# One decoder layer on eight cores: chunk 1's features made at the prologue's end, the context loads later in the queue

## The chip, the cores and the metric

The kernel runs on all eight NeuronCores of one Trainium2 chip. Each core computes one of the eight sequences of the batch with the same program and the same weights, and no core waits for another. The time is the device time of the slowest core, in microseconds (us). Engines are named as in the profile: PE (TensorE), DVE (VectorE), ACT (ScalarE), POOL (GpSimd) and SP (SyncE, which here only issues DMAs).

## The reference, cut to what matters

For each sequence of 512 tokens and 256 channels (float32) three blocks are added to the residual stream: an attention with a local window and a feature-map far field, a gated cross attention (mLSTM) on a second input, the context, and eight experts with sigmoid gates.

```
x = x + attention(layernorm(x))        # 16 heads of 16
x = x + mlstm(layernorm(x), ctx, ctx)  # 4 heads of 64, causal, gates from x and ctx
x = x + experts(layernorm(x))          # 8 experts, 256 -> 1024 -> 256

# attention, per head: q', k' are 24 positive random features of q, k
q' = exp(proj(q) - diag - rowmax) + 1e-4 ;  k' = exp(proj(k) - diag - max) + 1e-4
local  = softmax over the last 128 keys of q.k * scale (with the far mass in its norm)
far    = q' . cumsum(k' v) - (q'.k' inside the window)
out    = local + far, both under one normaliser
```

## The kernel before, in words

A sequence is cut into four chunks of 128 tokens, numbered 0 to 3. The prologue (up to about 46 us) normalises x, projects queries, keys and values, splits queries and keys into a high and a low float32r part, and writes them to `qk_dram`; SP reads them back as stacked rows, so that one product of a stack of 80 rows gives a score at full precision. These are the **score rows** (`load_dots(c, half)`, line 524, six DMAs of 64 KB). The features are treated alike: PE turns a chunk's q' and k' (`turn_features`, line 1521), ACT writes the high part (`features_high`), DVE the low part (`features_low`), both into the one buffer `fhl`, SP stores it to `f_dram` (`store_features`, line 537, four DMAs of 256 KB), and reads it back as the **feature rows** (`load_features`, line 544, twelve DMAs of 96 KB a chunk).

The attention loop takes chunk c in steps of two heads (pair u). A step of PE is: local scores of chunk c+1 (`scores`, a constant mask product of line 1549 and two products of line 1554), feature scores of chunk c (`feature_scores`, line 1565), the transposes of the probabilities of two steps ago (line 1575) and every other step their product with the values (line 1586). DVE takes row maxima of the scores (line 1135) and weighs the feature scores, ACT exponentiates (line 829), POOL adds. In steps 8 and 9 of a chunk the next chunk's first two pairs begin; so pair 0 of "scores of chunk 2, feature scores of chunk 1" runs at the end of chunk 0.

Every engine works in program order, and so does SP's DMA queue: a wait at the head of an engine holds all that is behind it. Eight PSUM banks are handed round by semaphores: `begin(name)` waits until the previous user of its bank is evacuated and then emits the **fillers** of the table `FILLERS`, products of constants (line 1476) that nobody reads. The context is used twice. `ctx_t` (512 KB, in the buffer `sqt`) is transposed by PE in four pieces at the steps of chunk 0 in `CTX_STEPS`, through bank E; ACT copies each piece out (line 843) at the start of its following step. `ctx_in` (four DMAs of 128 KB) is not read before the mLSTM (line 1685). Bank E is also used, in step 6 of chunk 0, by the key sums of chunk 1 (`sum_features`, line 1540).

From about 178 us on the experts' products fill PE until the end.

Of the kernel before, what the change touches and what calls it, by code (L numbers as in the profile page):

```python
# [13 lines left out]
P = 128  # L14
L = 512
D = 256
NT = L // P
# [7 lines left out]
HP = H // 2  # L25
QROWS = 80
FROWS = 3 * M
NH = 4
XD = D // NH
# [12 lines left out]
PIECES = 4  # L42
PCOLS = KC * HID // 2

CTX_STEPS = (0, 1, 4, 5)
STEPS = HP + 3
AHEAD = 2
LN2_STEP = 6
# [50 lines left out]
def prologue_groups():  # L99

    g = []

    def x1T(t):
        g.append((("x1T", t), "A%d" % (t % 2)))

    def queries_keys(t):
        g.append((("qk", t), ("B0", "B1", "B0", "C0")[t]))

    def qkT(t):
        g.append((("qkT", t), "DE"[t % 2]))  # L110

    def features(t):
        g.append((("xdq", t), ("A0", "A1", "C0", "C1")[t]))
        g.append((("xdk", t), "B%d" % (t != 2)))

    def values(t):
        g.append((("v", t), ("A0", "A1", "C0", "C1")[t]))

    def scores(*pairs):
        g.extend((("s", 0, u), "B%d" % (u % 2)) for u in pairs)  # L120

    g.extend([(("bias", 0), "D"), (("bias", 1), "E")])
    x1T(0), x1T(1), queries_keys(0), queries_keys(1), x1T(2), qkT(0), x1T(3), queries_keys(2), qkT(1), queries_keys(3)
    features(0), qkT(2), features(1), qkT(3), features(2), features(3)
    scores(0)
    g.append((("mkT",), "D"))
    values(0)
    g.append((("mkB",), "D"))
    scores(1)
    g.extend([(("qfT", 0), "E"), (("kfT", 0), "D")])  # L130
    scores(2, 3)
    values(1)
    scores(4, 5)
    values(2), values(3)
    scores(6, 7)
    g.append((("u", 0), "A0"))
    return g


# [7 lines left out]
def attention_groups():  # L147


    g = []  # L150
    for c in range(NT):
        last = c == NT - 1
        for s in range(STEPS):
# [16 lines left out]
                g.append((("st", c), "E"))  # L170
            if c == 0 and s in CTX_STEPS:
                g.append((("cxT", CTX_STEPS.index(s)), "E"))
            if c == 0 and s == AHEAD:
                g.extend([(("qfT", 1), "D"), (("kfT", 1), "E")])
            if s >= HP:
                g.extend(((("qfT", "kfT")[w], d), "E") for d, w in features_of_step(c, s))
            if s == 4 and c:
# [11 lines left out]

def features_of_step(c, s):  # L190

    if c == 0 and s in (AHEAD, AHEAD + 1):
        return [(1, s - AHEAD)]
    return [(c + 2, s - HP)] if s >= HP and s < HP + 2 and c + 2 < NT else []


# [27 lines left out]
def late_groups():  # L224
# [3 lines left out]
    for n, (u, j) in enumerate(FFN_STEPS):  # L228
# [3 lines left out]
        if j == 0:  # L232
# [9 lines left out]

FILLERS = {("x1T", 0): 5, ("sg", 0, 0): 10, ("sg", 1, 0): 20, ("sg", 2, 0): 6, ("sg", NT - 1, HP - 1): 6, ("pT", NT - 1, HP - 1): 8,
           ("x2T", NT - 2): 16, ("x2T", NT - 1): 16, ("x3T", 0): 28, ("rowT", 1): 13, ("x3T", 2): 13}

CONSTS_READY = 8
# [2 lines left out]
def decoder_kernel(nc, x, ctx, wqkv, bqkv, proj, wo, bo, igk, igb, fgk, fgb, onw, wg, bg, w1, b1, w2, b2, out):  # L251
# [4 lines left out]
    with ExitStack() as stack:  # L256
# [258 lines left out]
        def _(sp):  # L515
# [61 lines left out]
                    load_dots(0, 0)  # L577
                    load_dots(0, 1)

            sp.wait_ge(sq_read, NT)  # L580
            sp.dma_start(ctx_t, ctx[0, :, :].rearrange("(t p) d -> p t d", p=P)).then_inc(ctxt_loaded, 16)
            store_features(0)
            load_dots(1, 0)
            load_features(0, 0)
            load_features(0, 1)
            load_dots(1, 1)
            for t in range(NT):
                src = ctx[0, t * P:(t + 1) * P, :].rearrange("p (h d) -> p h d", h=NH)
                sp.dma_start(ctx_in[:, t, :, 0:XD], src).then_inc(ctx_loaded, 16)
            store_features(1)  # L590
            for c in range(NT - 1):
                if c + 2 < NT:
                    load_dots(c + 2, 0)
                load_features(c + 1, 0)
                if c + 2 < NT:
                    load_dots(c + 2, 1)
                load_features(c + 1, 1)
                if c + 2 < NT:
                    store_features(c + 2)
                if c == 1:  # L600

                    load_weights(0, 0)
                    load_weights(0, 1)

# [168 lines left out]
        def _(act):  # L773
# [59 lines left out]
            def scale_exp(c):  # L833
                act.wait_ge(t_ready, c + 1)
                nc.scalar.activation(e1[:, :], tt[:, :], ACT.Exp).then_inc(e1_ready, 1)
# [117 lines left out]
            scores_exp(0, 6)  # L953
            scores_exp(0, 7)
            scale_exp(0)
            for c in range(NT):
                last = c == NT - 1
                for s in range(STEPS):
# [59 lines left out]
        def _(dve):  # L1018
# [389 lines left out]
            scale_exponents(0)  # L1408
            denominator(0)
            scales(0)  # L1410
            for c in range(NT):
                last = c == NT - 1
                for s in range(HP):
# [45 lines left out]
        def _(pe):  # L1459
# [83 lines left out]
                    end(ins, "u", c)  # L1543

            def scores(c, u):
                if u % (H // 4) == 0:
                    pe.wait_ge(qs_loaded[u // (H // 4)], 96 * (c + 1))
                dst = begin("s", c, u)
                nc.tensor.matmul(dst[:, :], identr[:, :],  # L1549
                                 maskr[:, c % 2:c % 2 + 4, :].rearrange("p i n -> p (i n)"),  # L1550
                                 start=True, stop=False, skip_group_check=True)
# [292 lines left out]
            scores(0, 7)  # L1844
            pe.wait_ge(masks_ready, 1)
            sum_features(0, [0])
            def all_scores(c, s):
                for d, u in scores_of_step(c, s):
                    if d + 1 < NT:
                        scores(d + 1, u)  # L1850
                    feature_scores(d, u)


            for c in range(NT):
                last = c == NT - 1
                for s in range(STEPS):
# [15 lines left out]
                    if s == AHEAD and c >= 2:  # L1872
                        far_queries(c)
                    if c == 0 and s in CTX_STEPS:
                        if s == 0:
                            pe.wait_ge(ctxt_loaded, 16)
                        turn("cxT", CTX_STEPS.index(s), ctx_t[:, CTX_STEPS.index(s), :])
                    if c == 0 and s == AHEAD:
                        turn_features(1, 0)
                        turn_features(1, 1)  # L1880
                    if s >= HP:
                        for d, w in features_of_step(c, s):
                            turn_features(d, w)
# [58 lines left out]
```

## Time and profile before

Three timed runs gave 392.43, 393.85 and 423.17 us, median 393.85 us. The profiled execution:

| what | value |
|---|---|
| time of the profiled execution | 392.64 us |
| span of its slowest core (core 5), the one shown everywhere below | 390.9 us |
| what lies around the span | 1.7 us |
| spans of the eight cores | 388.0 to 390.9 us |
| PE busy | 355.7 us, 91% |
| DVE, ACT, POOL busy | 227.7, 202.6, 100.2 us |
| chain that ended last | PE 70%, DVE 12%, ACT 5%, SP's queue 3%, POOL 3%, DMA 3% |
| moved by DMA | 34.86 MB |
| clock PE was granted, mean | 0.964 |

The page cuts the span into 40 slices of 9.8 us. PE is busy nine tenths or more from slice 18 on, and seven to nine tenths before; the DMA engines are busy eight or nine tenths from slice 3 to slice 8, about 30 to 80 us, and two to five tenths in most slices after. "PEclk" is below 9 tenths in slices 3 to 8 and then only once. All that the change touches before the experts lies in these early slices, between 30 and 130 us. A row of a timeline gives the start, the length, the engine, the line of the kernel, the tiles and, in brackets, how long the engine was idle before and what released it.

### The profile page before, as it was taken

How to read it: one execution, taken by the hardware profiler on the slowest of the kernel's cores; microseconds unless marked ns; L12 is line 12 of the kernel's file. 1: busy time of each engine (PE TensorE's matmuls, PEld its weight loads, DVE VectorE, ACT ScalarE, POOL GpSimd, SP SyncE). 2: the span in 40 equal slices, each digit the busy share in tenths (PEclk: the TensorE clock that was granted, in tenths of full speed). 3: DMA queues.
4: the chain of work that ended last, by engine and by line, in shares of the span. 5: the costliest groups of instructions: out<-in, count | busy, mean ns of one | idle time of the engine just before them, and what ended most of it. 6: DMA issues, size and time to landing. Idle time of an engine off the chain costs nothing.

```text
span 390.9 us, 6460 instructions; the slowest of 8 cores (388.0 to 390.9 us)
## 1 busy us (share of the span) xinstructions
PE 355.7 (91%) x2353; PEld 303.3 (78%) x2353; DVE 227.7 (58%) x493; ACT 202.6 (52%) x451; POOL 100.2 (26%) x141
## 2 busy tenths in 40 slices
PE   6987588869889879988999999999999999999995
PEld 4476366757676657877999889989899898988985
DVE  5488845366596693687466544564644626464423
ACT  4315556256575355314834436765666656566442
POOL 8742822025264344753721000000000000000000
PEclk9998986878999999998999999999999999999999
DMA  6368998974495411221210001543140423300001
GB/s 138 77 156 179 185 141 172 126 155 104 103 181 144 120 57 54 79 85 54 56 54 3 2 0 55 151 120 107 53 151 15 137 80 107 109 1 2 1 2 54
DMA packets 48210, 34.86 MB, mean 89 GB/s; under 512 B 7721, under 2 KB 45873, under 8 KB 48178
## 3 DMA queue, kind: packets, MB, share of 16 engines
q1 hardware_dynamic: 47344, 33.39, 36.8%
q10 hardware_dynamic: 834, 1.05, 1.0%
q8 instruction: 19, 0.31, 0.3%
q14 instruction: 13, 0.11, 0.1%
HBM read 27.61 MB, written 6.82 MB: 88 GB/s over the span
## 4 chain that ended last, share of the span: by engine, by line
PE 70%; DVE 12%; ACT 5%; SPq 3%; POOL 3%; issue 3%; DMA 3%; POOLq 0%; DVEq 0%
PE bankA L1774 10%; PE bankB L1794 7%; PE bankB L1774 6%; PE bankC L1794 6%; PE bankC L1774 6%; PE bankE L1794 4%; PE bankD L1794 4%; PE bankC L1575 3%; PE bankB L1498 2%; SPq L533 2%; ACT E L829 2%; PE bankD L1685 2%; PE bankB L1476 2%; PE bankE L1540 2%; PE bankD L1586 1%
## 5 line engine op out<-in xcount | busy, mean ns | idle before, releaser
L1448 DVE TENSOR_TENSOR hidr<-kf,hidr 128x512 fp32r<-128x512 f32 x64 | 44.8, 700 | 86.9 <-ACT kf L1004 86.8
L756 POOL TENSOR_TENSOR E<-E,GP 128x512 f32<-128x512 f32 (+1 forms) x32 | 37.3, 1170 | 61.8 <-DVE GP L1160 61.5
L1774 PE MATMUL bankA<-qkhl,split 128*128 128x512 f32 (+1 forms) x192 | 44.0, 367 | 0.0
L1002 ACT ACTIVATE hidr<-bankA,b1p 128x512 fp32r<-128x512 f32 (+1 forms) x32 | 20.3, 635 | 37.3 <-PE bankA L1774 37.3
L1774 PEld LDWEIGHTS bankA<-qkhl,split 128*128 128x128 f32 x192 | 31.3, 189 | 4.9 <-issue 0.3
L1794 PEld LDWEIGHTS bankB<-split,hidr 128*128 128x128 f32 x240 | 32.0, 189 | 3.4 <-DVE hidr L1448 1.4
L1794 PE MATMUL bankB<-split,hidr 128*128 128x256 f32 x240 | 33.9, 282 | 0.7 <-DVE hidr L1448 0.7
L1794 PE MATMUL bankC<-split,hidr 128*128 128x256 f32 x240 | 33.9, 282 | 0.0
L974 ACT ACTIVATE GP<-bankC 128x512 f32<-128x512 f32 (+1 forms) x32 | 17.5, 546 | 26.8 <-PE bankC L1575 26.5
L1794 PEld LDWEIGHTS bankC<-split,hidr 128*128 128x128 f32 x240 | 31.0, 191 | 0.1
L1774 PE MATMUL bankB<-qkhl,split 128*128 128x256 f32 (+1 forms) x144 | 29.2, 346 | 1.1 <-DVE qkhl L1290 1.1
L1774 PE MATMUL bankC<-qkhl,split 128*128 128x256 f32 (+1 forms) x144 | 28.6, 340 | 0.0
L1160 DVE SCALAR_TENSOR_TENSOR GP<-bankB,aa,win 128x256 f32<-128x256 f32 (+1 forms) x64 | 25.4, 442 | 4.3 <-PE bankB L1565 4.3
L1002 ACT ACTIVATE hidr<-bankC,b1p 128x256 fp32r<-128x256 f32 (+1 forms) x24 | 14.0, 584 | 26.4 <-PE bankC L1774 26.4
L829 ACT ACTIVATE E<-bankA,nmx 128x256 f32<-128x256 f32 x48 | 22.3, 474 | 6.6 <-DVE nmx L1135 6.6
L1774 PEld LDWEIGHTS bankB<-qkhl,split 128*128 128x128 f32 x144 | 22.0, 193 | 4.4 <-issue 2.0
L1774 PEld LDWEIGHTS bankC<-qkhl,split 128*128 128x128 f32 x144 | 21.5, 189 | 2.6 <-issue 0.3
L1002 ACT ACTIVATE hidr<-bankB,b1p 128x256 fp32r<-128x256 f32 (+1 forms) x24 | 13.9, 580 | 16.7 <-PE bankB L1774 16.7
L1794 PEld LDWEIGHTS bankD<-split,hidr 128*128 128x128 f32 x144 | 20.1, 189 | 2.6 <-DVE hidr L1448 0.6
L1549 PE MATMUL bankA<-maskr,identr 128*128 128x512 f32 x24 | 14.6, 607 | 7.7 <-DMA split<-qk_dram 6.3
L1135 DVE TENSOR_REDUCE nmx<-bankA 128x2 f32<-128x512 f32 x24 | 16.4, 685 | 8.7 <-PE bankA L1554 8.2
L1794 PE MATMUL bankE<-split,hidr 128*128 128x256 f32 x144 | 21.2, 283 | 0.0
(320 smaller groups left out, 746.3 us busy)
## 6 DMA issues: line engine op xcount, KB each, us to landing
wraw<-in_w SPq DMA_DIRECT2D x16, 512.0 KB, 3.8
split<-f_dram SPq DMA_DIRECT2D x48, 96.0 KB
f_dram<-split SPq DMA_DIRECT2D x16, 256.0 KB, 4.3
qk_tm<-in_w SPq DMA_DIRECT2D x8, 512.0 KB, 3.7
wqkv_sb<-in_w SPq DMA_DIRECT2D x8, 512.0 KB, 4.3
split<-qk_dram SPq DMA_DIRECT2D x48, 64.0 KB, 3.6
qk_dram<-qkhl SPq DMA_DIRECT2D x2, 512.0 KB, 4.8
qk_dram<-qkhl_late SPq DMA_DIRECT2D x2, 512.0 KB, 6.6
```

Source lines behind the costliest of these rows:

```text
L533: sp.dma_start(dst[DH * r:DH * r + DH, :, :].bitcast(F32), qk_dram[c, s, j + half, :, :].rearrange("(h d) n -> d h n", d=DH))\
L756: nc.gpsimd.tensor_tensor(e, e, GW[:, u % 2, :, 0:slots(c), :], ALU.add).then_inc(p_ready, 1)
L829: ins = nc.scalar.activation(E2[c % 2][:, h, 0:slots(c), :], src[:, 0:slots(c), :], ACT.Exp, bias=nmx[:, h:h + 1], accum_out=sume[:, h:h + 1])
L974: nc.scalar.activation(PT[:, s % 2, :, 0:a, :], src, ACT.Copy).then_inc(evac_of("pT", c, s - 2), 1)
L1002: nc.scalar.activation(hidr[:, n % RING, 0, i * w:(i + 1) * w], bank("up", n)[:, i * w:(i + 1) * w], ACT.Relu, bias=b1p[:, e, k:k + 1])
L1135: nc.vector.tensor_reduce(nmx[:, 2 * u:2 * u + 2], src, AX.X, ALU.max, negate=True).then_inc(nmx_ready, 1)
L1160: ins = nc.vector.scalar_tensor_tensor(GW[:, u % 2, i, 0:slots(c), :], src[:, 0:slots(c), :], aa[:, h:h + 1], win[:, c % 2:c % 2 + slots(c ...
L1448: nc.vector.tensor_tensor(hidr[:, n % RING, 1, :], hid[:, n % RING, :], hidr[:, n % RING, 0, :].bitcast(F32), ALU.subtract).then_inc(hid_s ...
L1549: nc.tensor.matmul(dst[:, :], identr[:, :], maskr[:, c % 2:c % 2 + 4, :].rearrange("p i n -> p (i n)"), start=True, stop=False, skip_group ...
L1575: ins = nc.tensor.transpose(dst[:, o:o + P], E2[c % 2][:, 2 * u + i, k, :], ident[:, :])
L1774: ins = nc.tensor.matmul(dst[:, o:o + chunks * P], w1p[e % 2][w][:, c, k * P:(k + 1) * P], x3[s][:, c, tokens], start=m == 0, stop=m == le ...
L1794: ins = nc.tensor.matmul(dst, hidr[:, n % RING, s, o + t * P:o + (t + 1) * P], w2p[e % 2][w][:, k, :], start=k == 0 and m == 0 and t % 2 = ...
```

## The change

Four things are changed.

1. The turning and splitting of chunk 1's features moves from steps 2 and 3 of chunk 0 to the end of the prologue, on PE, ACT and DVE.
2. SP's queue is reordered: the load of `ctx_t` moves from behind the stores of queries and keys to behind `store_features(1)`, and the four loads of `ctx_in` from ahead of `store_features(1)` to behind `store_features(3)`, ahead of the first expert weights.
3. The context's transposes move from steps 0, 1, 4, 5 to steps 3, 4, 5, 6 of chunk 0.
4. In `scores` the bank is taken, and its fillers are emitted, ahead of the wait for the score rows; eight fillers each are added ahead of the scores of chunks 1 and 2, and those ahead of the feature scores of chunk 1 fall from 20 to 6.

```diff
--- before.py
+++ after.py
@@ -42,7 +42,7 @@
 PIECES = 4
 PCOLS = KC * HID // 2
 
-CTX_STEPS = (0, 1, 4, 5)
+CTX_STEPS = (3, 4, 5, 6)
 STEPS = HP + 3
 AHEAD = 2
 LN2_STEP = 6
@@ -134,6 +134,7 @@
     values(2), values(3)
     scores(6, 7)
     g.append((("u", 0), "A0"))
+    g.extend([(("qfT", 1), "D"), (("kfT", 1), "E")])
     return g
 
 
@@ -170,8 +171,6 @@
                 g.append((("st", c), "E"))
             if c == 0 and s in CTX_STEPS:
                 g.append((("cxT", CTX_STEPS.index(s)), "E"))
-            if c == 0 and s == AHEAD:
-                g.extend([(("qfT", 1), "D"), (("kfT", 1), "E")])
             if s >= HP:
                 g.extend(((("qfT", "kfT")[w], d), "E") for d, w in features_of_step(c, s))
             if s == 4 and c:
@@ -189,8 +188,6 @@
 
 def features_of_step(c, s):
 
-    if c == 0 and s in (AHEAD, AHEAD + 1):
-        return [(1, s - AHEAD)]
     return [(c + 2, s - HP)] if s >= HP and s < HP + 2 and c + 2 < NT else []
 
 
@@ -242,7 +239,7 @@
 
 
 
-FILLERS = {("x1T", 0): 5, ("sg", 0, 0): 10, ("sg", 1, 0): 20, ("sg", 2, 0): 6, ("sg", NT - 1, HP - 1): 6, ("pT", NT - 1, HP - 1): 8,
+FILLERS = {("x1T", 0): 5, ("s", 1, 0): 8, ("sg", 0, 0): 10, ("s", 2, 0): 8, ("sg", 1, 0): 6, ("sg", 2, 0): 6, ("sg", NT - 1, HP - 1): 6, ("pT", NT - 1, HP - 1): 8,
            ("x2T", NT - 2): 16, ("x2T", NT - 1): 16, ("x3T", 0): 28, ("rowT", 1): 13, ("x3T", 2): 13}
 
 CONSTS_READY = 8
@@ -577,17 +574,14 @@
                     load_dots(0, 0)
                     load_dots(0, 1)
 
-            sp.wait_ge(sq_read, NT)
-            sp.dma_start(ctx_t, ctx[0, :, :].rearrange("(t p) d -> p t d", p=P)).then_inc(ctxt_loaded, 16)
             store_features(0)
             load_dots(1, 0)
             load_features(0, 0)
             load_features(0, 1)
             load_dots(1, 1)
-            for t in range(NT):
-                src = ctx[0, t * P:(t + 1) * P, :].rearrange("p (h d) -> p h d", h=NH)
-                sp.dma_start(ctx_in[:, t, :, 0:XD], src).then_inc(ctx_loaded, 16)
             store_features(1)
+            sp.wait_ge(sq_read, NT)
+            sp.dma_start(ctx_t, ctx[0, :, :].rearrange("(t p) d -> p t d", p=P)).then_inc(ctxt_loaded, 16)
             for c in range(NT - 1):
                 if c + 2 < NT:
                     load_dots(c + 2, 0)
@@ -599,6 +593,9 @@
                     store_features(c + 2)
                 if c == 1:
 
+                    for t in range(NT):
+                        src = ctx[0, t * P:(t + 1) * P, :].rearrange("p (h d) -> p h d", h=NH)
+                        sp.dma_start(ctx_in[:, t, :, 0:XD], src).then_inc(ctx_loaded, 16)
                     load_weights(0, 0)
                     load_weights(0, 1)
 
@@ -953,6 +950,8 @@
             scores_exp(0, 6)
             scores_exp(0, 7)
             scale_exp(0)
+            features_high(1, 0)
+            features_high(1, 1)
             for c in range(NT):
                 last = c == NT - 1
                 for s in range(STEPS):
@@ -1408,6 +1407,8 @@
             scale_exponents(0)
             denominator(0)
             scales(0)
+            features_low(1, 0)
+            features_low(1, 1)
             for c in range(NT):
                 last = c == NT - 1
                 for s in range(HP):
@@ -1543,9 +1544,9 @@
                     end(ins, "u", c)
 
             def scores(c, u):
+                dst = begin("s", c, u)
                 if u % (H // 4) == 0:
                     pe.wait_ge(qs_loaded[u // (H // 4)], 96 * (c + 1))
-                dst = begin("s", c, u)
                 nc.tensor.matmul(dst[:, :], identr[:, :],
                                  maskr[:, c % 2:c % 2 + 4, :].rearrange("p i n -> p (i n)"),
                                  start=True, stop=False, skip_group_check=True)
@@ -1844,6 +1845,8 @@
             scores(0, 7)
             pe.wait_ge(masks_ready, 1)
             sum_features(0, [0])
+            turn_features(1, 0)
+            turn_features(1, 1)
             def all_scores(c, s):
                 for d, u in scores_of_step(c, s):
                     if d + 1 < NT:
@@ -1872,12 +1875,9 @@
                     if s == AHEAD and c >= 2:
                         far_queries(c)
                     if c == 0 and s in CTX_STEPS:
-                        if s == 0:
+                        if s == CTX_STEPS[0]:
                             pe.wait_ge(ctxt_loaded, 16)
                         turn("cxT", CTX_STEPS.index(s), ctx_t[:, CTX_STEPS.index(s), :])
-                    if c == 0 and s == AHEAD:
-                        turn_features(1, 0)
-                        turn_features(1, 1)
                     if s >= HP:
                         for d, w in features_of_step(c, s):
                             turn_features(d, w)
```

Line numbers of the changed kernel differ by one to three from those of before. On PE, from the prologue's end into step 0 of chunk 0 (bank A takes the scores, bank B the feature scores; `wraw` holds q', `kf` k', `sqt` the context). Before:

```order
L1540 MATMUL bankA<-kf,wdT 128x512 [waits evac_A0,masks_ready]
L1549 MATMUL bankA<-maskr,identr 128x512 [waits evac_A0,qs_loaded0]
L1554 MATMUL bankA<-split,split_0 128x256 x2
L1476 MATMUL bankB<-maskr,identr 128x384 [waits evac_B0]
L1476 MATMUL bankB<-maskr,identr 128x384 x9
L1565 MATMUL bankB<-split,split_1 128x128 [waits fs_loaded0]
L1565 MATMUL bankB<-split,split_1 128x128
L1487 MATMUL bankE<-ident,sqt 128x128 [waits evac_E,ctxt_loaded]
L1487 MATMUL bankE<-ident,sqt 128x128
```

Now:

```order
L1541 MATMUL bankA<-kf,wdT 128x512 [waits evac_A0,masks_ready]
L1532 MATMUL bankD<-ident,wraw 128x128 [waits evac_D,qf_ready]
L1532 MATMUL bankD<-ident,wraw 128x128 x3
L1532 MATMUL bankE<-ident,kf 128x128 [waits evac_E,kf_ready]
L1532 MATMUL bankE<-ident,kf 128x128 x3
L1477 MATMUL bankA<-maskr,identr 128x384 [waits evac_A0]
L1477 MATMUL bankA<-maskr,identr 128x384 x7
L1550 MATMUL bankA<-maskr,identr 128x512 [waits qs_loaded0]
L1555 MATMUL bankA<-split,split_0 128x256 x2
L1477 MATMUL bankB<-maskr,identr 128x384 [waits evac_B0]
L1477 MATMUL bankB<-maskr,identr 128x384 x9
L1566 MATMUL bankB<-split,split_1 128x128 [waits fs_loaded0]
```

The two turns of the features (wraw and kf into D and E) stand ahead of chunk 1's scores, the wait for the score rows (qs_loaded0) stands behind eight fillers, and the context's transpose is gone from step 0.

On PE, step 6 of chunk 0 from the product with the values on (bank C takes transposed probabilities, bank E first a piece of the context, then the key sums). Before:

```order
L1586 MATMUL bankD<-GP,v_tm 32x128 [waits evac_C1,evac_C0]
L1586 MATMUL bankD<-GP,v_tm 32x128 x3
L1575 MATMUL bankC<-ident,E 128x128 [waits p_ready,evac_C0]
L1575 MATMUL bankC<-ident,E 128x128
L1540 MATMUL bankE<-kf,wpT 128x512 [waits evac_E]
L1549 MATMUL bankA<-maskr,identr 128x512 [waits evac_A1]
L1554 MATMUL bankA<-split,split_0 128x256 x2
```

Now:

```order
L1587 MATMUL bankD<-GP,v_tm 32x128 [waits evac_C1,evac_C0]
L1587 MATMUL bankD<-GP,v_tm 32x128 x3
L1576 MATMUL bankC<-ident,E 128x128 [waits p_ready,evac_C0]
L1576 MATMUL bankC<-ident,E 128x128
L1488 MATMUL bankE<-ident,sqt 128x128 [waits evac_E]
L1488 MATMUL bankE<-ident,sqt 128x128
L1541 MATMUL bankE<-kf,wpT 128x512 [waits evac_E]
L1550 MATMUL bankA<-maskr,identr 128x512 [waits evac_A1]
```

The last piece of the context now stands in the step of the key sums, in the same bank E, so that the key sums wait for ACT's copy of that piece.

On SP's queue, from the second half of chunk 0's feature rows on. Before:

```order
L552 DMA split_1<-f_dram 24x8x128 x3
L552 DMA split<-f_dram 24x8x128 x3
L533 DMA split_0<-qk_dram 16x8x128 x3
L533 DMA split<-qk_dram 16x8x128 x3
L589 DMA ctx_in<-in_ctx 128x4x64 x4
L541 DMA f_dram<-split_2 128x4x128 x4
L533 DMA split_0<-qk_dram 16x8x128 x3
L533 DMA split<-qk_dram 16x8x128 x3
```

Now:

```order
L549 DMA split_1<-f_dram 24x8x128 x3
L549 DMA split<-f_dram 24x8x128 x3
L530 DMA split_0<-qk_dram 16x8x128 x3
L530 DMA split<-qk_dram 16x8x128 x3
L538 DMA f_dram<-split_2 128x4x128 x4
L584 DMA sqt<-in_ctx 128x4x256
L530 DMA split_0<-qk_dram 16x8x128 x3
L530 DMA split<-qk_dram 16x8x128 x3
```

`ctx_in` left this place, the store of chunk 1's features (f_dram) follows the score rows at once, and the context `sqt` stands between it and the score rows of chunk 2.

## Rows read from the trace of the kernel before

**Rows 1.** SP's timeline: start, length of issuing, line, tiles, count, up to 111 us.

```profile
30.59 2.21 SPq L581 DMA_DIRECT2D sqt<-in_ctx  x1
...
53.21 5.50 SPq L589 DMA_DIRECT2D ctx_in<-in_ctx  x4
61.46 2.30 SPq L541 DMA_DIRECT2D f_dram<-split  x4
63.86 3.53 SPq L533 DMA_DIRECT2D split<-qk_dram  x6
...
107.58 2.34 SPq L541 DMA_DIRECT2D f_dram<-split  x4
...
110.87 0.73 SPq L522 DMA_DIRECT2D wqkv_sb<-in_w  x1
```

**Rows 2.** PE's timeline, chunk 0 and its end.

```profile
48.27 0.50 PE L1549 MATMUL bankA<-maskr,identr 128*128 128x512 f32 x1 [2.18 <-DMA split<-qk_dram]
...
52.36 0.51 PE L1565 MATMUL bankB<-split,split 72*128 72x128 f32 x2 [0.35 <-DMA split<-f_dram]
...
55.19 0.60 PE L1531 MATMUL bankD<-ident,wraw 128*128 128x128 f32 x4
...
60.17 0.79 PE L1549 MATMUL bankA<-maskr,identr 128*128 128x512 f32 x1 [2.44 <-DMA split<-qk_dram]
...
67.16 1.02 PE L1540 MATMUL bankE<-kf,wpT 128*128 128x512 f32 x2
...
70.21 0.44 PE L1575 MATMUL bankC<-ident,E 128*128 128x128 f32 x2
72.31 0.50 PE L1549 MATMUL bankA<-maskr,identr 128*128 128x512 f32 x1 [1.66 <-DMA split<-qk_dram]
...
72.88 5.23 PE L1476 MATMUL bankB<-maskr,identr 128*128 128x384 f32 x20
77.95 0.40 PE L1565 MATMUL bankB<-split,split 72*128 72x256 f32 x2
```

**Rows 3.** The chain of waits, around the first feature rows: start, length, what.

```profile
46.95 5.36 DMA split<-f_dram
```

**Rows 4.** DVE's timeline: the prologue's end, and the second split of chunk 1's features.

```profile
48.84 0.20 DVE L1151 TENSOR_TENSOR aa<-gps,sume 128x16 f32<-128x16 f32 x1
...
60.74 0.69 DVE L1122 TENSOR_TENSOR split<-bankE,split 128x512 fp32r<-128x512 f32 x1 [1.06 <-ACT split L815]
```

**Rows 5.** Issues of the page: size of one, median us to landing.

```profile
f_dram<-split SPq DMA_DIRECT2D x16, 256.0 KB, 4.3
...
sqt<-in_ctx SPq DMA_DIRECT2D x1, 512.0 KB, 7.9
ctx_in<-in_ctx SPq DMA_DIRECT2D x4, 128.0 KB, 5.8
```

**Rows 6.** Windows: length, busy of each engine, PE's clock, DMA share, GB/s.

```profile
53.20:62.00 8.80, 5.71 (x42) 4.64 (x40) 5.80 (x14) 6.02 (x20) 2.90 (x4) 0.85 1.01 117
54.00:56.00 2.00, 1.76 (x13) 1.48 (x13) 1.86 (x6) 1.63 (x6) 1.11 (x2) 1.00 1.31 86
61.50:66.00 4.50, 4.50 (x24) 3.42 (x25) 2.35 (x6) 2.93 (x11) 1.13 (x2) 0.50 0.90 188
83.00:88.00 5.00, 3.83 (x18) 3.40 (x17) 4.46 (x11) 2.96 (x11) 2.96 (x3) 0.53 0.91 207
...
107.60:123.00 15.40, 14.20 (x115) 11.43 (x116) 12.24 (x28) 9.84 (x34) 8.95 (x7) 1.00 0.87 176
```

**Rows 7.** ACT's timeline in steps 6 and 7 of chunk 0.

```profile
66.18 0.76 ACT L843 ACTIVATE cxT<-bankE 64x256 f32<-64x256 f32 x2
...
68.44 0.21 ACT L829 ACTIVATION_READ_ACCUMULATOR E<-bankA,nmx 128x1 f32 x1
```

**Rows 8.** PE's timeline at the ends of chunks 1 and 2.

```profile
101.67 1.23 PE L1476 MATMUL bankB<-maskr,identr 128*128 128x384 f32 x6
...
125.94 0.48 PE L1565 MATMUL bankB<-split,split 72*128 72x256 f32 x2
```

**Rows 9.** SP's timeline from 113 to 119.5 us: the first half of chunk 3's feature rows.

```profile
113.17 3.82 SPq L552 DMA_DIRECT2D split<-f_dram  x6
```

## The prediction

> **What bounds the kernel now.** The chain that ended last is 70% PE; from about 178 us on it is PE alone. The change works before that, so what counts is how much earlier or later PE passes 130 us. I read SP's queue first. It issues the context tile at 30.59 us, the four context loads from 53.21 us for 5.50 us, and only at 61.46 us the store of chunk 1's features [rows 1]; the score rows of chunk 2 follow at 63.86 us. Then PE's row of chunk 0 [rows 2]: it stands still for 2.18 us before 48.27, for 2.44 us before 60.17 and for 1.66 us before 72.31, each time for score rows on their way, and then runs 20 fillers (5.23 us) before the first feature score of chunk 1 at 77.95 us. So this stretch is set by transfers, and the fillers fill a wait for feature rows. The store is late because its second split ends on DVE only at 61.43 us [rows 4], behind turns that sit in steps 2 and 3. From 77.95 us on the order of work is the same in both kernels, so I measure the change by when that product comes, and then look at chunk 3.
>
> **Features of chunk 1 in the prologue.** PE's two turns (0.60 us for the first [rows 2], the second alike) fall into the 2.18 us in which PE waits before 48.27 us. DVE's scales end at 49.04 us [rows 4]; two splits of 0.69 us end at about 50.4 us, before SP ends the score rows at 53.17 us. The maxima behind them slip by 1.4 us, which the wait until 52.36 us for the first feature rows [rows 2] hides. Cost nothing; if that cover were gone, 1.4 us. The store is then issued at 53.2 instead of 61.46 us: 8.3 us earlier for everything behind it in the queue.
>
> **The context tile behind the store.** Its transposes now begin in step 3, so PE, in order, waits there for the tile before it may take step 4. When does it land? From 53.2 to 62.0 us DMA moved 8.80 us x 117 GB/s = 1.03 MB [rows 6]. Of this 0.52 MB were the four context loads of 128 KB [rows 5], which are gone, so 0.51 MB of rows were outstanding at 53.2. Behind them come now four stores of 256 KB (1.05 MB) and the tile (0.52 MB) [rows 5]: 2.08 MB. At the 188 and 207 GB/s of the windows in which a store led the traffic [rows 6] this takes 10.0 to 11.1 us, so it lands at 63.2 to 64.3. A second view: score rows issued right behind a store reached PE at 72.31 us, 10.8 us after that store's first issue at 61.46 [rows 1, 2]; 53.2 + 10.8 = 64.0, and 2.6 us more, 66.6, if the 0.51 MB come first at about 200 GB/s. Least is 60.2, when PE would go on anyway for its score rows (60.17). I take **64.0**. The new wait costs 3.8 us at this point. What stands behind it in PE's order are steps 4 to 7, and behind those the whole of chunk 1.
>
> **Steps 4 to 7.** Before, they took from 60.17 to 70.65 us (70.21 + 0.44), 10.5 us [rows 2]. They now hold two more pieces of the context, some 0.25 us each on PE: 0.5 us. And one new wait: the key sums of chunk 1 need bank E, which ACT frees when it copies the last piece, now behind the exponentials of step 6. Those ended at 68.65 us and a copy takes 0.76 us [rows 7], 69.4 us, where the key sums began at 67.16 [rows 2]: up to 2.2 us. Less than that if ACT has caught up during PE's long wait, at least nothing; ACT waited little in these steps, so I take 1.5 us, nearer the upper end. So PE is ready for chunk 2's scores at 64.0 + 10.5 + 0.5 + 1.5 = 76.5 us. By then their rows (0.39 MB, right behind the tile) and the first half of the feature rows (0.59 MB) have landed, at the same rates at about 66 and 69 us: both waits are gone.
>
> **Fillers.** Eight before the scores and six after, at 1.06 us for six at full clock (101.67 to 102.73) [rows 8]: 1.4 and 1.1 us. With rows present they stand on the path. The scores take 0.57 us (72.31 to 72.88). The first feature score comes at 76.5 + 1.4 + 0.6 + 1.1 = 79.5 us against 77.95: **1.5 us later**. With the ends of both waits: from 3.8 us earlier (60.2, no bank wait) to 4.8 us later (66.6, 2.2 us).
>
> **The context loads ahead of chunk 3's feature rows.** The four loads now stand behind the store at 107.58 us. Issuing them took 5.50 us, and the two weights ended at 111.60 [rows 1], so the rows of chunk 3, issued from 113.17 us [rows 9], start at about 111.6 + 5.5 = 117.1, 3.9 us later. They were issued by 117.0 and such rows landed 5.36 us behind the last issue [rows 3, 9]: about 122.4 us, while PE needs them at 125.94 [rows 8]. Slack 3.6 us, so 0.3 us by issuing. By traffic: 0.52 MB at the lowest rate, 86 GB/s while these loads ran [rows 6], takes 6.1 us, 2.5 us over the slack. I take 0.7 us between 0 and 2.5, near the issuing row, since the DMA share of 0.87 from 107.6 to 123 us [rows 6] leaves room. The weights behind are needed much later.
>
> While the loads of 256-byte pieces ran, DMA moved 86 GB/s at its highest share, 1.31, against 188 with a store [rows 6]. The Trainium skill (DMA: Bandwidth & Descriptors, Specifications) puts the least transfer for line rate at 512 B and says that smaller ones are read, modified and written; the trace agrees. By that rule the loads would cost as much as a store of twice the bytes, an estimated 5.1 us at 207 GB/s, 1.5 us over the slack instead of 0.7, and the time 0.8 us more; it also speaks for taking them out of 53 us, where they crowd rows that PE waits for.
>
> **Sum.** 392.64 us, the profiled execution's own time, + 1.5 + 0.7 = **394.8 us**. That execution is 1.2 us under the median of 393.85. Ends: 392.64 - 3.8 = 388.8, and 392.64 + 4.8 + 2.5 = 399.9. A measurement of this kernel can tell about 2% from no change, 7.9 us, and none of these reaches that.
>
> **Rivals.**
> *The tile comes in time.* If it lands by 60.2 us, nothing holds PE in step 3, the chain of store and rows is 8 us shorter, and only PE's own order is left: 60.2 + 10.5 + 0.5 + 0 to 1.5 + 3.1 = 74.3 to 75.8 us for the first feature score, 3.7 to 2.2 us earlier; the time 389 to 391. For it: a store's first 8 us of head start, and that the removed loads were the slowest traffic. Against: by then only the outstanding 0.51 MB can have passed at these rates, and 1.57 MB stand behind it. Chance 0.25.
> *It cancels.* PE's clock was 0.50 over 61.5 to 66 us [rows 6]; with fillers ahead of the waits it may be full in steps 4 to 7, 1.5 to 2 us less, which takes back the loss: 392 to 393.5. Against: the wait in step 3 has no fillers and grows. Also here belongs that the earlier store changes nothing because PE's order decides. Chance 0.12.
> *Slower beyond 2%.* The tile holds PE much longer. At the mean rate of 53.2 to 62.0 us, 117 GB/s, the 2.08 MB take 17.8 us: landing at 71.0, 7.0 us later than I say, the first feature score at 86.5, and the time 401.8 us. It decides from a landing at about 69.7 us on (400.5). For it: that is the rate this very stretch had. Against: the slow loads are gone from it. Chance 0.05.
> The forecast has 0.58, with a range of its own from 392 to 399.
>
> **How the numbers follow.** The likeliest time is 394.8 us. The range takes in the time at which the tile comes early and stops short of the two far ends: 389.5 to 398.8 us. Faster by over 2% (below 384.8) would need more than any case gives: 0.02. Slower by over 2%: the last rival, 0.05. Within: 0.93.
>
> **What would show it.** The store of chunk 1's features at about 53 us on SP's queue, the tile behind it. On PE a wait of 4 to 6 us before the first transpose of the context (line 1488, bank E), released by the DMA of sqt, and step 4 at about 64 us: if that row stands at 60 us, the first rival holds; at 70, the last. No wait for DMA before chunk 2's scores and before the first feature score, at about 79.5 us. A wait on ACT's copy before the key sums in step 6. Before chunk 3's first feature score (line 1566) a wait for f_dram of under 1 us, or of more if the loads crowd it. I would be wrong if the transfers of different kinds do not queue behind each other, or if chunk 1 takes back the shift by itself.

## The result and the profile after

The changed kernel takes **404.21 us** (median of 4 runs, 403.65 to 405.03) against 393.36 us of the kernel before in the same session: a ratio of 1.028 with an interval of [1.0251, 1.031], slower by 10.9 us. The forecast was 394.8 us, within 2%, and the range ended at 398.8. Ratios leave out runs in which one die was disturbed, medians keep them and would move by at most 0.5 us without them, and of two experiments whose profiled run was such a one no row is shown.

The profiled execution took 403.68 us. Its spans by core (span, mean granted clock):

```profile
core 0: 392.6 us, clock 0.965
core 1: 396.6 us, clock 0.944
core 2: 401.9 us, clock 0.941
...
core 6: 394.4 us, clock 0.960
```

Before, all eight cores lay between 388.0 and 390.9 us. Now they differ by 9.3 us, and the slowest sets the time. So two cores are read here, the slowest (2) and the fastest (0). PE's timeline of core 2 (start, length, line, tiles, shape, count, idle time before it and what ended it):

```profile
51.59 0.44 PE L1566 MATMUL bankB<-split,split 72*128 72x128 f32 x2 [1.38 <-DMA split<-f_dram]
...
68.24 0.69 PE L1488 MATMUL bankE<-ident,sqt 128*128 128x128 f32 x2 [11.86 <-DMA sqt<-in_ctx]
68.58 0.78 PE L1550 MATMUL bankA<-maskr,identr 128*128 128x512 f32 x1
...
77.85 1.72 PE L1541 MATMUL bankE<-kf,wpT 128*128 128x512 f32 x2 [1.81 <-ACT cxT L840]
...
82.83 1.66 PE L1477 MATMUL bankA<-maskr,identr 128*128 128x384 f32 x8
84.33 0.39 PE L1550 MATMUL bankA<-maskr,identr 128*128 128x512 f32 x1
84.56 0.40 PE L1555 MATMUL bankA<-split,split 80*128 80x256 f32 x2
84.80 1.22 PE L1477 MATMUL bankB<-maskr,identr 128*128 128x384 f32 x6
85.86 0.40 PE L1566 MATMUL bankB<-split,split 72*128 72x256 f32 x2
...
110.94 0.40 PE L1566 MATMUL bankB<-split,split 72*128 72x256 f32 x2
...
137.54 0.48 PE L1566 MATMUL bankB<-split,split 72*128 72x256 f32 x2
```

The last three rows of line 1566 are the first feature scores of chunks 1, 2 and 3.

And of core 0, the tile, the key sums and the first feature score of chunk 1:

```profile
64.37 0.69 PE L1488 MATMUL bankE<-ident,sqt 128*128 128x128 f32 x2 [9.72 <-DMA sqt<-in_ctx]
...
73.40 1.13 PE L1541 MATMUL bankE<-kf,wpT 128*128 128x512 f32 x2 [1.52 <-ACT cxT L840]
...
79.77 0.40 PE L1566 MATMUL bankB<-split,split 72*128 72x256 f32 x2
```

The waits for score rows ahead of step 4 and of chunk 2's scores [rows 2] are gone, and no wait for feature rows has come in place of the fillers ahead of chunk 1's first feature score; instead PE stands for 11.86 us in step 3 for the context tile, and for 1.81 us before the key sums. Core 0 passes the first feature score of chunk 1 at 79.77 us, the forecast's 79.5; core 2 passes it at 85.86. SP's queue on core 2, which answers to [rows 1]:

```profile
52.03 5.55 SPq L538 DMA_DIRECT2D f_dram<-split  x4
57.63 1.08 SPq L584 DMA_DIRECT2D sqt<-in_ctx  x1
58.81 3.38 SPq L530 DMA_DIRECT2D split<-qk_dram  x6
62.29 5.82 SPq L549 DMA_DIRECT2D split<-f_dram  x6
...
118.12 3.12 SPq L598 DMA_DIRECT2D ctx_in<-in_ctx  x4
```

The store starts at 52.03 us, but issuing its four pieces takes 5.55 us instead of 2.30. That the rows ahead of it, still on their way, hold the issuing up is likely, and not shown. The chain that ended last runs through the tile:

```profile
57.63 10.56 DMA sqt<-in_ctx
```

Last, windows of core 2 (length, busy time of PE, its weight loads, DVE, ACT and POOL, granted clock, DMA share, GB/s): until the tile lands, steps 4 to 7, and a stretch of chunk 2.

```profile
52.00:68.20 16.20, 3.83 (x20) 2.89 (x18) 4.06 (x11) 3.50 (x14) 2.90 (x4) 0.57 1.06 171
68.20:83.10 14.90, 13.05 (x68) 9.23 (x69) 5.69 (x15) 7.96 (x29) 2.90 (x4) 0.66 0.22 46
116.00:126.00 10.00, 10.00 (x51) 9.47 (x54) 7.22 (x16) 4.98 (x18) 4.89 (x4) 0.50 0.81 222
```

The same for core 0, the first two to its own landing and steps, the third at the same place in chunk 2:

```profile
52.00:64.30 12.30, 2.10 (x14) 1.47 (x12) 3.24 (x9) 3.54 (x14) 2.81 (x4) 0.73 1.11 209
64.40:77.00 12.60, 10.34 (x67) 7.17 (x68) 5.53 (x15) 7.97 (x29) 2.58 (x4) 0.86 0.35 59
110.00:120.00 10.00, 8.79 (x75) 7.44 (x74) 8.93 (x20) 7.79 (x28) 6.71 (x6) 1.00 0.93 233
```

Core 2 moved 2.77 MB (16.2 x 171) before its tile was there, core 0 2.57 MB; steps 4 to 7 had a clock of 0.66 and 0.86, of the two levels 1.2 and 2.4 GHz; and core 2 ran ten microseconds of chunk 2 at 0.50, core 0 at 1.00 as the kernel before did [rows 6].

### The profile page after: what moved, and what is told of

Its sections match the earlier page's. It is cut to its first block, busy times and chain, and to the rows that moved or that the text cites. A ratio compares the mean times of both kernels' runs of the same rounds, so it can differ in the third digit from the quotient of the medians.

```text
span 401.9 us, 6462 instructions; the slowest of 8 cores (392.6 to 401.9 us)
## 1 busy us (share of the span) xinstructions
PE 359.3 (89%) x2355; PEld 306.5 (76%) x2355; DVE 227.8 (57%) x493; ACT 202.3 (50%) x451; POOL 100.0 (25%) x141
## 4 chain that ended last, share of the span: by engine, by line
PE 71%; DVE 11%; SPq 4%; ACT 4%; issue 3%; POOL 3%; DMA 3%; POOLq 0%; DVEq 0%
PE bankA L1775 10%; PE bankB L1795 7%; PE bankC L1795 6%; PE bankC L1775 6%; PE bankB L1775 6%; PE bankE L1795 4%; PE bankD L1795 4%; PE bankC L1576 3%; DMA sqt<-in_ctx 3%; PE bankE L1541 2%; PE bankB L1499 2%; SPq L538 2%; PE bankD L1587 2%; PE bankD L1686 2%; PE bankB L1566 2%
## 5 line engine op out<-in xcount | busy, mean ns | idle before, releaser
L1576 PE MATMUL bankC<-ident,E 128*128 128x128 f32 x112 | 21.0, 311 | 1.1 <-POOL E L753 1.1
```

The lines of the kernel that those rows point to most:

```text
L1576: ins = nc.tensor.transpose(dst[:, o:o + P], E2[c % 2][:, 2 * u + i, k, :], ident[:, :])
```

## The experiments

The kernel before measured 393.67, 393.71 and 393.32 us in the three sessions; gains and losses in us are medians against it.

**1. The tile early, all else changed.** Its load goes back ahead of `store_features(0)`.

```diff
+            sp.wait_ge(sq_read, NT)
+            sp.dma_start(ctx_t, ...).then_inc(ctxt_loaded, 16)
             store_features(0)
...
             store_features(1)
-            sp.wait_ge(sq_read, NT)
-            sp.dma_start(ctx_t, ...).then_inc(ctxt_loaded, 16)
```

> The changed kernel with one load put back: the context tile is issued ahead of the store of chunk 0's features, as before. Theory 1, the loss is PE's wait for the tile in step 3 (9 to 12 us in the trace) and what it leaves behind: the wait is gone, step 4 begins with its score rows at about 59 us, the first feature score of chunk 1 comes at 74 to 77 us instead of 85.9, and the time is 388 to 392 us. Rival, the loss sits in the other edits (fewer fillers and a clock that falls around 110 us, the key sums behind ACT in bank E, the context loads ahead of chunk 3's rows): the wait goes, but the time stays above 396 us.

Measured: 396.02 us, ratio 1.0073 [1.0045, 1.0101]; 2.4 us slower than before. The tile's place is worth 8.5 of the 10.9 us. What is left is no wait for the tile. PE on core 5:

```profile
60.18 0.77 PE L1550 MATMUL bankA<-maskr,identr 128*128 128x512 f32 x1 [4.08 <-DMA split<-qk_dram]
...
69.13 2.08 PE L1541 MATMUL bankE<-kf,wpT 128*128 128x512 f32 x2 [1.71 <-ACT cxT L840]
```

The wait for bank E is still there. Ahead of step 4 PE waits 4.08 us for score rows, with less to do before it: the context's pieces no longer stand in steps 0 and 1. Against experiment 2 that wait costs nothing: step 4 begins at 58.9 us in the mean of the eight cores, and at 59.1 there, where those pieces are back in steps 0 and 1.

**2. The tile early and the context's steps as before.** Experiment 1 with one line more.

```diff
-CTX_STEPS = (3, 4, 5, 6)
+CTX_STEPS = (0, 1, 4, 5)
```

> As the kernel with the tile's load put back, and the four pieces of the context transposed in steps 0, 1, 4, 5 again. Theory: the key sums no longer wait for ACT in bank E (1.8 us in the trace of the changed kernel), so 1 to 2 us less than with steps 3 to 6: 387 to 391 us. Rival, transfers set that place again once the tile is early (feature rows of chunk 1 land at about 68 to 72 us): no difference beyond 0.5 us.

Measured: 391.86 us, ratio 0.9952 [0.992, 0.9985]; 1.8 us faster than before. The steps 3 to 6 thus cost another 4.2 us (396.02 - 391.86). In the mean of the eight cores step 4 and what follows, up to chunk 1's first feature score, take 13.8 us here and 17.2 in experiment 1: of these 3.5 us, 2.2 lie ahead of the key sums, where the piece and the wait for bank E are, and 1.3 behind them, with a cause that is not shown. The key sums of core 5, now without a wait:

```profile
66.26 1.91 PE L1541 MATMUL bankE<-kf,wpT 128*128 128x512 f32 x2
```

**3. Fillers in the wait for the tile.** The wait moves into `turn`, behind `begin`, with 32 fillers ahead of it.

```diff
+            ("cxT", 0): 32 in FILLERS
-                        if s == CTX_STEPS[0]:
-                            pe.wait_ge(ctxt_loaded, 16)
-                        turn("cxT", ..., ctx_t[:, ...])
+                        turn("cxT", ..., ctx_t[:, ...],
+                             (ctxt_loaded, 16) if s == CTX_STEPS[0] else None)
```

> The changed kernel with 32 more fillers between the taking of bank E and the wait for the tile in step 3, so PE works while it waits. The tile lands as late as before (61 to 68 us on the eight cores). Theory, part of the loss is the clock that the standstill takes down (steps 4 to 7 took 13.5 to 17 us where the forecast had 12.5): the clock is full at step 4 on most cores, steps 4 to 7 take about 11 us, and the time falls by 2 to 4 us to 400 to 402. Rival, the clock costs little there because ACT sets these steps: 403 to 405 us.

Measured: ratio 1.024 [1.0191, 1.029]; the interval overlaps that of the change. On core 2 the tile came as late as before, at the end of 8 us of fillers and 3.51 us of waiting, and steps 4 to 7 ran at a clock of 0.88 instead of 0.66:

```profile
57.17 7.95 PE L1477 MATMUL bankE<-maskr,identr 128*128 128x384 f32 x32
68.63 0.68 PE L1488 MATMUL bankE<-ident,sqt 128*128 128x128 f32 x2 [3.51 <-DMA sqt<-in_ctx]
...
84.01 0.41 PE L1566 MATMUL bankB<-split,split 72*128 72x256 f32 x2
```

```profile
68.60:82.50 13.90, 11.53 (x75) 8.39 (x76) 6.69 (x19) 8.35 (x30) 2.91 (x4) 0.88 0.27 58
```

From the tile to the first feature score it took 15.4 us, not 17.6. So the half clock behind the standstill is worth about 2 us on this core. In the mean of the eight cores this stretch took 15.6 instead of 16.8 us, 1.2 us less, and two cores still needed over 17. The time lies where the rival had it. Two things stand against a gain: the tile landed later in this execution, at 66.4 us in the mean instead of 64.2, although SP's queue is the same, and five cores still ran some 10 us of chunk 2 at half clock.

**4. The tile late, alone.** The kernel before, with the tile's load behind `store_features(1)`, `CTX_STEPS` (3, 4, 5, 6) and the wait in step 3; features, context loads and fillers untouched.

> The kernel before with one thing changed: the tile's load behind the store of chunk 1's features and its transposes in steps 3 to 6; features, context loads and fillers as before. Theory 1: the store is issued at 61 us, the tile lands at 68 to 72 us, PE waits for it in step 3, and the time is 402 to 408 us, as slow as the whole change or slower. Rival, the tile's wait is harmless by itself and needs the other edits: under 397 us.

Measured: 406.33 us, ratio 1.0315 [1.028, 1.0351]; 12.7 us slower, 11.0 to 13.8 by the interval. Experiments 1 and 2 together give 8.5 and 4.2 for the same two edits; that they agree to a tenth is chance. The loss is the tile's place and the context's steps.

**5. The features alone.** The kernel before with `features_high`, `features_low` and `turn_features` of chunk 1 in the prologue, and nothing else.

> The kernel before with one part of the change alone: chunk 1's features are turned and split in the prologue; tile, context loads, fillers and the context's steps stay as they were. Theory A (the moved features free the queue: the store goes out earlier, and its rows no longer hold PE before the first feature score): with 20 fillers still there, about 1 to 3 us less than the kernel before, 391 to 393 beside 393.7. Theory B (the gain of 1.8 us with the tile put back comes from the fillers and the later context loads, and the store waits behind the context loads as before): no difference, 393 to 394.5, the store issued at about 58 us. If the turns or splits in the prologue have a price, over 395.

Measured: 390.26 us, ratio 0.9917 [0.9887, 0.9946]; 3.5 us faster, more than theory A said. SP on core 1: the store follows the context loads without a pause, 4.4 us earlier than in [rows 1].

```profile
52.68 4.33 SPq L586 DMA_DIRECT2D ctx_in<-in_ctx  x4
57.06 2.88 SPq L538 DMA_DIRECT2D f_dram<-split  x4
```

**6 and 7. Fillers without late loads, and late loads without the new fillers.** Experiment 2 with the context loads at their old place (6), or with the old fillers and the old order in `scores` (7).

> The kernel of the second experiment (all of the change but the tile and the context's steps), with the four context loads back at their old place ahead of the store. Theory A (it is the place of the context loads that brings the store to 52 us): the store at about 57.5 us, the feature rows later, a wait of 1 to 3 us before chunk 1's first feature score, 393 to 395. Theory B (the 20 fillers were longer than the wait that they filled): the time stays at 391 to 392.5, since 14 fillers (some 3.4 us at full clock) are gone and the wait takes their place only in part.

> The kernel of the second experiment with the old 20 fillers before chunk 1's first feature score, none before the scores. Theory A (with the rows there, the fillers stand on PE's path): 22 fillers become 20, all of them on the path, so within 1 us of the second experiment's 391.9, in either direction. Theory B (the eight before the scores keep the clock up): a third or more of the cores run chunk 1 at half clock for longer, 393 to 395.

Measured: 392.28 us, ratio 0.997 [0.9939, 1.0001], and 391.9 us, ratio 0.9954 [0.9926, 0.9983]. In time, 6 came out as theory B said and 7 as theory A. Neither adds to the gain of the features; both intervals overlap that of experiment 5, so a small loss from either isn't shown. In 6 the feature rows are late, as theory A said, here on core 0 by 0.67 us:

```profile
71.48 0.51 PE L1565 MATMUL bankB<-split,split 72*128 72x256 f32 x2 [0.67 <-DMA split<-f_dram]
```

**8. Idle time filled at the starts of chunks 1 and 2.** Experiment 2; in `turn_features` `begin` goes ahead of the wait.

```diff
+            ("kfT", 2): 4, ("kfT", 3): 4 in FILLERS
```

> The kernel of the second experiment with four fillers in each of the two waits for key features at the start of chunks 1 and 2 (0.8 and 1.1 us of idle PE there, released by DVE). Theory A (the half clock of some 10 us in chunk 2, which three of eight cores showed and which costs such a core 3.3 us, follows the idle time at that chunk's start): no core at half clock between 100 and 130 us, the slowest core's span from 390 down to about 386.5, the time 388 to 389.5. Theory B (what brings the half clock lies elsewhere): the same number of cores show it, 391 to 393, at most 0.5 us more for the fillers that outlast the wait.

Measured: 391.67 us, ratio 0.996 [0.993, 0.9991], the same as experiment 2. The clock did what theory A said: no core was at half clock between 100 and 130 us. Core 5 of experiment 2, then core 1 here:

```profile
104.00:114.00 10.00, 9.95 (x43) 9.49 (x43) 7.21 (x17) 4.70 (x17) 4.62 (x4) 0.50 0.75 198
```

```profile
103.00:113.00 10.00, 8.70 (x74) 7.42 (x74) 9.39 (x22) 7.02 (x26) 6.39 (x5) 1.00 0.94 188
```

But the time was not: four fillers outlast the wait that they fill, and from chunk 2's to chunk 3's first feature score the cores take 23.9 to 24.2 us instead of 23.2. And other stretches set the slowest core: cores 4 and 5 (389.1 and 389.4 us) ran at half clock from about 54 to 70 us, core 1 (389.6 us) from 143 to 150.

**9. The tile in pieces.** The change with four loads of 128 KB and a semaphore for each; PE waits in each step for its own.

> The changed kernel with the context tile loaded in four pieces of 128 KB, one semaphore each; PE waits in each of steps 3 to 6 for its own piece. Theory A (the tile lands late because of what the queue holds ahead of it): the first piece lands hardly earlier than the tile did, by at most a quarter of 0.52 MB at some 190 GB/s, 2 us; 402 to 404. Theory B (the tile itself takes long, since it shares the engines with the rows issued behind it): on the slow cores, where 10.6 us pass from its issue to its landing, the first piece is there 4 us or more before the last; PE waits until about 63 to 64 us instead of 68; 397 to 400.

Measured: 400.74 us, ratio 1.0187 [1.0157, 1.0216], 3.4 us better than the change, between the two theories. Core 1, SP's issue and PE's first piece:

```profile
59.52 2.44 SPq L585 DMA_DIRECT2D sqt<-in_ctx  x4
```

```profile
64.83 0.69 PE L1489 MATMUL bankE<-ident,sqt 128*128 128x128 f32 x2 [7.26 <-DMA sqt<-in_ctx]
```

The first piece is there 4.4 to 6.0 us after the issue on the eight cores; the whole tile took 6.4 to 10.6. PE waited for none of the other three.

**10. The tile ahead of the store.** The change with the tile's load one place earlier, ahead of `store_features(1)`.

> The changed kernel with the tile's load one place earlier, ahead of the store of chunk 1's features instead of behind it; PE's order is that of the change. Theory A (four stores of 256 KB ahead of the tile are what makes it late): it is issued at about 52.5 us and lands at 55 to 59, before PE wants it (about 60 us, since the score rows of chunk 1's second half end there); the time is that of the kernel with the early tile, 396, or up to 1 us more for the later store. Theory B (the feature rows of chunk 0, still outstanding at 52 us, are what holds it): it lands at 62 us or later, 399 to 402.

Measured: 397.07 us, ratio 1.0096 [1.007, 1.0123], near theory A. Core 3:

```profile
52.59 0.43 SPq L583 DMA_DIRECT2D sqt<-in_ctx  x1
```

```profile
59.95 0.69 PE L1488 MATMUL bankE<-ident,sqt 128*128 128x128 f32 x2 [4.38 <-DMA sqt<-in_ctx]
```

One place in the queue is worth 7.1 us, and the tiles of all cores land within 58.5 to 60.6 us. Still the tile needs 7 to 9 us from its issue, so something else delays it as well: what was outstanding at 52 us, or the store issued right behind it. This run does not tell the two apart.

**11. Rows held until the tile is there.** The change with `sp.wait_ge(ctxt_loaded, 16)` behind the tile's load.

> The changed kernel with one wait more on SP's queue: the score and feature rows behind the tile are issued only when the tile has landed. Theory B (the rows behind the tile share the engines with it and hold it back): the tile lands 2 to 4 us earlier on the slow cores (64 to 66 instead of 68), the rows still land before PE wants them at about 77 and 80 us; 399 to 402. Theory A (only what stands ahead counts): the tile lands where it did, 66 to 68 us on the slow cores; 403 to 406.

Measured: 402.32 us, ratio 1.0247 [1.0213, 1.0282], in time not told from the change. Core 1:

```profile
59.84 0.81 SPq L584 DMA_DIRECT2D sqt<-in_ctx  x1
66.24 2.67 SPq L530 DMA_DIRECT2D split<-qk_dram  x6
```

From issue to landing the tile now takes 5.2 to 7.0 us on the eight cores, mean 6.3; in the change it was 6.4 to 10.6, mean 7.9. So rows issued behind the tile do hold it back, by 1.6 us in the mean and by about 3.5 between the worst cores of the two runs. But in this execution SP issued the tile 1.3 us later in the mean, and up to 2.2 us later than on the change's core 2, which took back most of the gain. A later issue by itself does not shorten the way: in experiment 3, with the change's queue, the tile was issued later still, at 58.5 us in the mean, and took 8.0 us.

**12. Fewer fillers.** Features in the prologue and the late context loads, tile and context's steps as before, no fillers ahead of the scores and the old order there.

```diff
-FILLERS = {..., ("sg", 1, 0): 20, ...
+FILLERS = {..., ("sg", 1, 0): 6, ...
```

> Chunk 1's features in the prologue and the context loads late, tile and the context's steps as before, no fillers ahead of the scores, and 6 instead of 20 ahead of chunk 1's first feature score. Theory A (with the rows already there all 20 stand on PE's path): 14 fillers of some 0.2 us, 2.8 us at full clock, are gone: 388 to 389.5. Theory B (they keep the clock up, or the feature rows are not there yet): what the fillers leave is waited for or lost to half clock, 391 to 393.

Measured: 390.36 us, ratio 0.9909 [0.9882, 0.9937], the lowest ratio with experiment 5; the two are not told apart, and both beat the kernel before. On core 6 the first feature score comes with no wait at 72.08 us:

```profile
71.01 1.23 PE L1477 MATMUL bankB<-maskr,identr 128*128 128x384 f32 x6
72.08 0.40 PE L1566 MATMUL bankB<-split,split 72*128 72x256 f32 x2
```

## Why the prediction was wrong

The forecast named the right mechanism, a tile that holds PE in step 3, and put the first feature score of chunk 1 at 79.5 us. The profiled time is 8.8 us over the sum. Step by step, on core 2:

**Where the tile lands: mis-sized.** Said 64.0, came at 68.24: +4.2 us. The wait before it, 11.86 us on core 2, is longer than the 4 to 6 said also because PE came to it at 56.4 us. The sum had 2.08 MB to move at 188 to 207 GB/s from 53.2 us on. Core 2 moved 2.77 MB at 171 GB/s from 52.0 us on. Two things were left out: the rows issued *behind* the tile, which share the engines with it (experiment 11), and the spread over cores. In this execution the tile landed between 61.4 and 68.2 us, in the mean at 64.2. The forecast hit the mean, while the metric is the slowest core. Even on core 0 the 64.3 us come from 2.57 MB and an earlier start, so that two errors cancelled there. Why one core needs 10.6 us for the tile and another 6.4 is not shown; cores on which the store's issuing took longest issued the tile last.

**Steps 4 to 7: mis-sized.** From the tile to the first feature score 15.5 us were said; core 0 took 15.4, core 2 17.6: +2.1. The two more pieces and the wait for bank E are there (1.5 said, 1.81 and 1.52 measured). What was missing is that the long standstill is followed by half clock for most of these steps: 0.66 on core 2. The rival "it cancels" expected a fuller clock here from the fillers; it had the sign reversed, for the reason that stood against it there: the standstill has no fillers in it. By experiments 1 and 2 the context's steps cost 4.2 us in all, not the 2.0 of the sum.

**"From 77.95 us on" the shift is handed on: wrong.** Chunk 2, from its first feature score to chunk 3's, took 26.6 us on core 2 and on five more cores, which ran some 10 us of it at half clock. Before, it took 23.2 us, from the row below to 125.94 us [rows 8] (+3.4):

```profile
102.73 0.40 PE L1565 MATMUL bankB<-split,split 72*128 72x256 f32 x2
```

Cores 0 and 6 did not run at half clock there; they took 23.2 us as before, and have the spans of 392.6 and 394.4 us. No row of before could show this; the forecast's own assumption that equal order means equal time was the step.

**The context loads ahead of chunk 3: nothing.** Said 0.7. Line 1566 of chunk 3 begins at 137.54 us with no wait (-0.7). That PE came there late will have helped: with the loads at the same place, core 0 of experiment 12 came at about 119 us and waited for these rows:

```profile
119.33 0.48 PE L1566 MATMUL bankB<-split,split 72*128 72x256 f32 x2 [0.52 <-DMA split<-f_dram]
```

These make 4.2 + 2.1 + 3.4 - 0.7 = 9.0 us; chunk 1 adds 0.3, and 0.5 less from chunk 3 on leads to the 8.8.

**The rest as said.** Features in the prologue cost nothing: the store stands at 52.03 us on SP. Experiment 5 shows that they alone gain 3.5 us, which the sum had hidden in the wait that replaced it. The fillers took 1.5 and 1.06 us against 1.4 and 1.1 said. The waits for rows are gone.

**The rivals.** "The tile comes in time" did not hold: no core had the tile before 61.4 us. "Slower beyond 2%" named the place and its rate, 117 GB/s; the tile landed before its point of 69.7 us, and the time passed 401.8 all the same through the clock. Its chance of 0.05 was too small: the rates of one core were taken for those of the worst of eight, though [rows 6] spread from 86 to 207 GB/s on one core alone.

## What to carry to other kernels

When a load that an in-order engine waits for is moved back in a queue, count what stands ahead of it, what is issued right behind it, and what is still in flight, and take the slowest core's rate and not the mean: one place in the queue was worth 7.1 us here. A change of several parts hides its good one: features alone gained 3.5 us while the tile's place and the context's steps lost 12.7. And a wait without work in it was paid again behind it, in clock: 1.2 us in the mean of the cores (experiment 3).

## What the runs showed of the hardware

Transfers of one queue do not end strictly one after the other: with the rows behind it held back, the 512 KB tile landed 6.3 us after its issue instead of 7.9 (means of eight cores). And on all eight cores of the change the first score row behind the tile landed 0.65 to 4.0 us ahead of it, as the profile pairs landings with issues: on core 2 it was issued at 58.81 us and landed 5.4 us later, where the tile landed at 68.19. The Trainium skill (DMA: Bandwidth & Descriptors, Queues, rings and completion order) says that each DMA engine takes descriptors in the order of the ring, but that a later one may finish before an earlier one and completion is not first in, first out per issuing engine; the trace agrees with the latter, by these 0.65 to 4.0 us.

A half clock of about 10 us in chunk 2 came on 37 of 64 cores in the eight profiled kernels with eight fillers ahead of the scores and six before the first feature score (the change and experiments 1 to 3, 6 and 9 to 11), on 2 of 16 in the kernel before and experiment 5, and on none of 8 in experiments 8 and 12. Filling the idle time of 0.8 and 1.1 us at the starts of chunks 2 and 1 took it away (experiment 8). But the idle time alone does not bring it: ahead of the clock's fall in chunk 2 PE was idle for 0.84 and 0.81 us on core 2 of the change, and for 0.84 and 0.81 us at the same two products of the kernel before, whose clock held. Experiment 12 has the six fillers without the eight. Which of the fillers brings it, and why only on some cores, stays open.
